# Layer 0 attention of a two-layer block: two-bank score slots and alternating value accumulators

## The diff under test

A slot holds two units instead of three (16 slots in a chunk), the ring 9 slots of 1024 instead of 6 of 1536, and the banks set free hold a second pair of accumulators: chunk m uses pair m % 2, so that its first value product waits for the emptying of chunk m-2 and no longer for that of chunk m-1. Within a slot, all score products with `kt` now come ahead of all those with `klow`.

```diff
 def chunk_slots_l0():
     units = [(j, par) for j in range(NT) for par in range(2)]
-    return [units[i:i + 3] for i in range(0, len(units), 3)]
+    return [units[i:i + 2] for i in range(0, len(units), 2)]
...
-    R0 = 6
+    R0 = 9
...
-            ring = sb(ps, f"c_ring_{s}", [128, R0 * 1536], BF16)
+            ring = sb(ps, f"c_ring_{s}", [128, R0 * 1024], BF16)
...
-            sl = [pt(ps, f"c_sl{i}_{s}", [128, 1536]) for i in range(2)]
-            po = [pt(ps, f"c_po{i}_{s}", [128, 512]) for i in range(2)]
+            sl = [pt(ps, f"c_sl{i}_{s}", [128, 1024]) for i in range(2)]
+            po = [[pt(ps, f"c_po{i}{par}_{s}", [128, 512]) for par in range(2)] for i in range(2)]
...
                                 if hi > 0:
                                     ins = tensor.matmul(dst[:, 0:hi], kt[p0:p0 + 64, g * T + j * 128:g * T + (j + 1) * 128],
                                                         slab[p0:p0 + 64, q0:q0 + hi], start=True, stop=True)
+                            for u, (j, par) in enumerate(cs[i]):
+                                p0 = 64 * par
+                                dst = sl[n % 2][:, u * 512:(u + 1) * 512]
+                                hi = max(0, min(512, (j + 1) * 128 - ck * 512))
                                 if hi < 512:
                                     ins = tensor.matmul(dst[:, hi:512], klow[g % 2][p0:p0 + 64, j * 128:(j + 1) * 128],
...
                             tensor.wait_ge(c.S('s_exp'), b['s_exp'] + v + 1)
-                            if i == 0 and m >= 1:
-                                tensor.wait_ge(c.S('o_ev'), b['o_ev'] + m)
+                            if i == 0 and m >= 2:
+                                tensor.wait_ge(c.S('o_ev'), b['o_ev'] + m - 1)
                             for u, (j, par) in enumerate(cs[i]):
-                                e0 = (v % R0) * 1536 + u * 512
+                                e0 = (v % R0) * 1024 + u * 512
...
-                                    ins = tensor.matmul(po[par][:, 0:hi], va[g % 2][:, v0:v0 + 128], ring[:, e0:e0 + hi],
+                                    ins = tensor.matmul(po[m % 2][par][:, 0:hi], va[g % 2][:, v0:v0 + 128], ring[:, e0:e0 + hi],
...
-                        r0 = (n % R0) * 1536
+                        r0 = (n % R0) * 1024
                         c.inc(scalar.activation(ring[:, r0:r0 + w], sl[n % 2][:, 0:w], AT.Exp, scale=0.125), 's_exp')
...
-                            vector.tensor_copy(slab[0:64, q0:q0 + 512], po[0][0:64, :])
-                            vector.tensor_copy(slab[64:128, q0:q0 + 512], po[1][64:128, :])
-                            vector.tensor_copy(zr[0:1, 0:512], po[0][64:65, :])
-                            vector.tensor_copy(zr[0:1, 512:1024], po[1][0:1, :])
+                            vector.tensor_copy(slab[0:64, q0:q0 + 512], po[m % 2][0][0:64, :])
+                            vector.tensor_copy(slab[64:128, q0:q0 + 512], po[m % 2][1][64:128, :])
+                            vector.tensor_copy(zr[0:1, 0:512], po[m % 2][0][64:65, :])
+                            vector.tensor_copy(zr[0:1, 512:1024], po[m % 2][1][0:1, :])
                             c.inc(vector.drain(), 'o_ev')
```

More of the change, by code:

```diff
@@ L720, in s_tensor @@
                                 if hi > 0:
-                                    ins = tensor.matmul(po[par][:, 0:hi], va[g % 2][:, v0:v0 + 128], ring[:, e0:e0 + hi],
+                                    ins = tensor.matmul(po[m % 2][par][:, 0:hi], va[g % 2][:, v0:v0 + 128], ring[:, e0:e0 + hi],
                                                         start=(j == 0), stop=(j == NT - 1), skip_group_check=True)
                                 if hi < 512:
-                                    ins = tensor.matmul(po[par][:, hi:512], va[g % 2][:, v0 + 192:v0 + 320],
+                                    ins = tensor.matmul(po[m % 2][par][:, hi:512], va[g % 2][:, v0 + 192:v0 + 320],
                                                         ring[:, e0 + hi:e0 + 512],
@@ L769, in s_vector @@
                                     e = band_at(g, par, j, ck, a)
-                                    r0 = (n % R0) * 1536 + u * 512
+                                    r0 = (n % R0) * 1024 + u * 512
                                     c.inc(vector.tensor_copy(ct[:, e:e + z - a], ring[:, r0 + a:r0 + z]), 'dg_sv')
```

## The program it belongs to

```python
idx = jnp.clip(pos[None, :] - pos[:, None], -MAX_REL, MAX_REL) + MAX_REL
rk2 = rel_k[idx]
rv2 = rel_v[idx]
attn1 = jnp.einsum('bhqd,bhkd->bhqk', q, k)
attn2 = jnp.einsum('bhqd,qkd->bhqk', q, rk2)
attn = jax.nn.softmax((attn1 + attn2) / scale, axis=-1)
w1 = jnp.einsum('bhqk,bhkd->bhqd', attn, v)
w2 = jnp.einsum('bhqk,qkd->bhqd', attn, rv2)
x = (w1 + w2).transpose(0, 2, 1, 3).reshape(B, S, E)
out = x @ Wo.T + bo
```

## The kernel as it stood

| what | value |
|---|---|
| time, median of 3 runs (lowest, highest) | 5977.46 us (5911.16, 6082.68) |
| the profiled execution, its own time | 5831.14 us |
| its span, slowest core | 5829.6 us |
| PE busy (whole span) | 4490.3 us, 77% |
| ACT busy (whole span) | 2295.5 us, 39% |
| DVE busy (whole span) | 2499.5 us, 43% |
| L741, exponentials of this stage | 704 instructions, 948.4 us; idle before them 232.3 us |
| L721 and L724, value products | 355.8 and 342.8 us; idle before them 49.0 and 108.6 us, ended by DVE's L783 |

### Profiler output for the unedited kernel

One profiled execution on the slowest core, in us unless ns is written; L12 is line 12 of the kernel. 1 busy time (PEld: TensorE's weight loads), 2 busy tenths in 40 slices (PEclk: granted clock), 3 DMA queues, 4 the chain that ended last, 5 costly groups with the idle time before them and its releaser, 6 DMA issues. The chain is left out here.

```text
span 5829.6 us, 65859 instructions; the slowest of 8 cores (5776.3 to 5829.6 us)
## 1 busy us (share of the span) xinstructions
PE 4490.3 (77%) x21986; PEld 1784.4 (31%) x21986; DVE 2499.5 (43%) x4379; ACT 2295.5 (39%) x2077; POOL 304.3 (5%) x530
## 2 busy tenths in 40 slices
PE   1002988887577887799997898888577888789999
PEld 0001442222332221244443342222233222244444
DVE  5685552222584222244443552222477222244444
ACT  0001357877034554122222347777123555222222
POOL 0021000000000000000000000000000000000000
PEclk7556989989787555899998998999788555799999
DMA  6997310000331000511114310000332000231111
GB/s 202 338 318 218 114 51 8 8 8 14 83 120 46 1 1 2 167 39 51 39 39 99 125 75 12 8 8 5 71 113 77 1 1 1 75 120 50 40 39 44
DMA packets 210740, 412.44 MB, mean 71 GB/s; under 512 B 84656, under 2 KB 123440, under 8 KB 205680
## 3 DMA queue, kind: packets, MB, share of 16 engines
q1 hardware_dynamic: 152432, 261.81, 14.5%
q0 software_dynamic: 57984, 146.41, 8.3%
HBM read 319.98 MB, written 117.54 MB: 75 GB/s over the span
## 5 line engine op out<-in xcount | busy, mean ns | idle before, releaser
L741 ACT ACTIVATE c_ring<-c_sl 128x1536 bf16<-128x1536 f32 (+1 forms) x704 | 948.4, 1418 | 232.3 <-PE c_sl L706 132.4
L1149 ACT ACTIVATE e_ring<-e_sl 128x1536 bf16<-128x1536 f32 (+3 forms) x400 | 530.7, 1331 | 452.4 <-PE e_sl L1120 450.7
L1134 PE MATMUL e_po<-e_ring,v1a 128*128 128x512 bf16 (+3 forms) x1280 | 501.6, 531 | 119.1 <-DVEq L1173 118.8
L1332 PE MATMUL f_pG<-f_wg,f_xq 128*128 128x512 fp8e4 x2048 | 490.0, 383 | 53.4 <-DMA f_wu<-h_wu 31.9
L1410 DVE SCALAR_TENSOR_TENSOR f_gu<-f_pU,f_sc,f_sg 128x512 f32<-128x512 f32 x256 | 192.3, 751 | 703.9 <-PE f_pU L1339 676.2
L1339 PE MATMUL f_pU<-f_wu,f_xq 128*128 128x512 fp8e4 x2048 | 483.9, 379 | 0.0
L1360 PE MATMUL f_pD<-f_wd,f_vT 128*128 128x512 fp8e4 x2048 | 450.4, 381 | 2.6 <-ACT f_vT L1382 2.6
L724 PE MATMUL c_po<-c_ring,c_va 128*128 128x512 bf16 (+3 forms) x1152 | 342.8, 381 | 108.6 <-DVEq L783 108.6
L1120 PE MATMUL e_sl<-uT 32*128 32x512 bf16 (+3 forms) x1280 | 394.0, 520 | 25.7 <-ACT e_ring L1149 11.7
L721 PE MATMUL c_po<-c_ring,c_va 128*128 128x512 bf16 (+3 forms) x1280 | 355.8, 359 | 49.0 <-DVEq L783 48.8
L1375 ACT ACTIVATE f_sg<-f_pG,f_sc 128x512 f32<-128x512 f32 x256 | 176.0, 688 | 421.4 <-PE f_pG L1332 421.4
(11 more groups left out here) (219 smaller groups left out, 5563.1 us busy)
## 6 DMA issues: line engine op xcount, KB each, us to landing
wq_t<-wgT SPq DMA_DIRECT2D x16, 2048.0 KB, 13.6
wq_t<-wuT SPq DMA_DIRECT2D x16, 2048.0 KB, 12.6
wq_t<-wdT SPq DMA_DIRECT2D x16, 2048.0 KB, 13.5
p_xt<-x SPq DMA_DIRECT2D x32, 512.0 KB, 4.7
a_xt<-x SPq DMA_DIRECT2D x32, 512.0 KB, 4.6
h_g<-a_gt POOLq DMA_DIRECT2D x32, 512.0 KB, 4.2
h_xb<-a_xt POOLq DMA_DIRECT2D x32, 512.0 KB, 3.0
m_gt<-h_g SPq DMA_DIRECT2D x32, 512.0 KB, 3.5
```

What stands on the lines that cost most here:

```text
L741: c.inc(scalar.activation(ring[:, r0:r0 + w], sl[n % 2][:, 0:w], AT.Exp, scale=0.125), 's_exp')
L1134: ins = tensor.matmul(po[par][:, q0:q0 + w], v1a[:, v0:v0 + 128], ring[:, e0:e0 + w], start=(j == 0), stop=(j == 4 * ck + 3), skip_group_c ...
L1149: c.inc(scalar.activation(ring[:, r0:r0 + w], sl[n % 2][:, 0:w], AT.Square), 's_exp')
L1332: ins = tensor.matmul(pG[ib % 2][:], xq[t % 2][:, k * 128:(k + 1) * 128], wg[:, k * INNER + ib * 512:k * INNER + (ib + 1) * 512], start=(k ...
```

## Measured

Change in run time: -4.3%.

| | before | after |
|---|---|---|
| time, median (lowest to highest) | 5944.31 us (5838.36 to 6082.68) | 5627.07 us (5622.48 to 5681.14) |
| ratio after / before | | 0.9574, 95% interval 0.9472 to 0.9676 |
| span of the profiled execution | 5829.6 us | 5623.2 us |
| the stage, second sequence, first to last exponential | 590.8 us | 486.7 us |
| of that a chunk (/ 32) | 18.5 us | 15.2 us |

Some executions, mostly of the kernel before but also the one of 5681.14 us after, ran with a lower clock on a die; the ratios and the times given for the experiments leave them out, which is why this ratio is not the quotient of the two medians.

What follows compares the result with a forecast made beforehand. ScalarE's exponentials were taken as the limit inside a chunk, with both engines stopping at its end. From 18.5 to 16.5 us a chunk, 2.0 us less for 64 chunks, saves 128 us: 5850 us, range 5770 to 5930.

Steps and rivals of the forecast that it cites:

- the time that it started from: Whole kernel before the change: 5977.46 us, from which the forecast's saving was taken to reach 5850 us.
- the time of a chunk after the change: Layer 0 attention: a chunk would take 16.5 us with a little idle time left, against 18.5 us before.
- the next chunk's value products would no longer wait: Chunk ends in layer 0 attention: two accumulator sets remove TensorE's wait for VectorE's emptying, 2.5 us a boundary.
- ScalarE would then work almost without a pause: Layer 0 attention: ScalarE's idle time at chunk ends, 3.6 us a chunk, would mostly go, leaving a little.
- a saving of 128: Layer 0 attention: 2.0 us less for each of 64 chunks on a core, 128 us in all.
- The 1.05 us: ScalarE in layer 0 attention: upper cost of one 1024-element exponential, by its row; sixteen take 16.8 us a chunk.
- the 0.99: ScalarE in layer 0 attention: lower cost of one 1024-element exponential, 1.40 - (1.455 - 1.051); sixteen take 15.9 us.
- Splitting a chunk into more exponentials: ScalarE's added work: sixteen 1024-element exponentials for ten of 1536 and one of 1024, 15.9 to 16.8 us against 15.0.
- TensorE's own work, estimated at 15 us a chunk: Layer 0 attention: TensorE's work per chunk, estimated from the steady slots, stays just below ScalarE's.
- The feared gap before each exponential: Shorter slots leave 0.31 us before each exponential: 21.8 us a chunk, 6188 us; slower by over 2% had chance 0.05.
- three products in 1.44 us: After a chunk's end: TensorE returns slow, three products taking 1.44 us against a usual 0.6 to 0.8.

## Looking back

### Why the prediction had the way right and the size too small

The mechanism was right; two terms of its sum were mis-sized, the time that it started from and the time of a chunk after the change. The forecast was that the next chunk's value products would no longer wait for the emptying of the only pair of accumulators, and that ScalarE would then work almost without a pause. Both came: TensorE's idle time before value products went from 157.6 us to 0.8, ScalarE's before exponentials from 232.3 us to 8.1. The main cause of the measured gain (4.3% by the ratio, 206 us or 3.5% between the profiled executions) is this stop at each chunk's end. With it put back alone (one pair of accumulators, two-unit slots kept) the stage took 627.1 us a sequence; with it in place as before 590.8; after the change 486.7. With the stop alone taken away from the kernel before, three-unit slots kept (both heads' products then share a bank, so that their values are mixed), the stage took 476.4 us and the kernel 5593.6 to 5610.2 us. The smaller slots bring nothing themselves: they cost 10.3 us a sequence where there is no stop, and 36 us where there is one. They are the means by which two pairs of accumulators fit into eight banks. The new order of the score products moved the stage by 0.4 us.

The first step that failed is the start of the sum. The forecast of 5850 us is 5977.46, the median of three runs of the kernel before, less a saving of 128. But the stage lengths and rows behind the saving come from the profiled execution, which took 5831.14 us. Other executions of the same kernel took as little as 5826.67 us. This step alone put the forecast 146 us too high, the larger part of the miss of 223 us: from 5831 the same saving gives 5703.

The second is the size of the saving, and in it one term, the time of a chunk after the change. It was put at 16.5 us, from sixteen exponentials at 0.99 to 1.05 us (15.9 to 16.8) with some idle time left. Measured were 15.2 us: sixteen at 0.944 (15.1) and 0.1 of idle. Over 64 chunks the 1.3 us are some 80 us, all of the difference between the forecast saving of 128 us and the 206 us that the spans show. The two errors do not cancel; both went the same way. With the measured saving, but the same start, the forecast would have been 5771 us.

The mistake was to take a record's length for the pace. The 1.05 us was the mean length of a record; the 0.99 came from the busy time over the count of the longer exponentials, 447.2 / 320 = 1.40 (less the difference between the two lengths), which mixes those that follow each other with those that start after a pause. In a row of exponentials the next one's record starts before the last one's ends; a lone one of 1024 elements is 1.02 us long, and two in a row take 1.94, so that the second costs 0.92. The kernel before showed this too, for 1536 elements: ten in a row took 13.56 us, which the forecast itself quoted, and where ScalarE had two full slots waiting at the start of the stage, the rows are these (start us, length us, engine, line, operation, count):

```profile
849.33 2.79 ACT L741 ACTIVATE c_ring<-c_sl 128x1536 bf16<-128x1536 f32 x2
852.41 1.45 ACT L741 ACTIVATE c_ring<-c_sl 128x1536 bf16<-128x1536 f32 x1 [0.29 <-PE c_sl L706]
```

And the kernel after, at the same point:

```profile
857.29 1.94 ACT L745 ACTIVATE c_ring<-c_sl 128x1024 bf16<-128x1024 f32 x2
859.56 1.02 ACT L745 ACTIVATE c_ring<-c_sl 128x1024 bf16<-128x1024 f32 x1 [0.33 <-PE c_sl L710]
```

2.79 - 1.45 = 1.34 us is the cost of one more exponential of 1536, against the 1.40 of the forecast; ten of 1.34 and one of 0.92 are 14.3 us, sixteen of 0.92 are 14.7. Splitting a chunk into more exponentials therefore costs ScalarE about 0.4 us, where the forecast set 0.9 to 1.8 (15.9 to 16.8 against 15.0).

The Trainium skill's page "ScalarE: Activation LUTs", section "What ACT_TABLE_LOAD costs", states 186 ns + 0.833 ns an element for an instruction with immediate scale and bias, as these are, and an overlap of about 93 ns between neighbours; by it a length of 1.04 us and a pace of 0.95 are estimated for 1024 elements. The length agrees (median 1.042 us), and the overlap is there, somewhat larger: the trace's pace is 0.92.

The forecast also set "TensorE's own work, estimated at 15 us a chunk" just below ScalarE's 16.5. In fact the two are level. With the band's score products left out, and nothing taken from ScalarE, the stage became 12.9 us shorter and the exponentials' pace went from 0.944 to 0.923 us: in slots with a band TensorE leads, with an exponential every 1.00 us against 0.92 in the others.

The feared gap before each exponential (0.31 us, 6188 us in all) did not come: ScalarE's idle time before 1024 exponentials was 8.1 us. It had been read at one place, behind a stop, just after TensorE had been at half its clock. Another stop of the kernel before, of the same 2.33 us, has no such gap; the clock did not fall there:

```profile
887.51 0.81 PE L724 MATMUL c_po<-c_ring,c_va 128*128 128x512 bf16 x3 [2.33 <-DVEq L783]
888.95 14.97 ACT L741 ACTIVATE c_ring<-c_sl 128x1536 bf16<-128x1536 f32 x11 [2.21 <-PE c_sl L698]
...
961.68 1.44 PE L724 MATMUL c_po<-c_ring,c_va 128*128 128x512 bf16 x3 [2.33 <-DVEq L783]
964.18 1.45 ACT L741 ACTIVATE c_ring<-c_sl 128x1536 bf16<-128x1536 f32 x1 [3.27 <-PE c_sl L698]
965.95 13.56 ACT L741 ACTIVATE c_ring<-c_sl 128x1536 bf16<-128x1536 f32 x10 [0.32 <-PE c_sl L706]
```

The two windows behind these stops have the granted clock after the busy times:

```profile
888.00:890.00 2.00, 2.00 (x11) 0.43 (x9) 0.00 (x0) 1.05 (x1) 0.85 (x2) 1.00 0.02 2
962.00:964.00 2.00, 2.00 (x6) 0.27 (x4) 0.00 (x0) 0.00 (x0) 0.96 (x2) 0.50 0.02 2
```

At 1.00 ScalarE stands idle 2.21 us, at 0.50 3.27 + 0.32 us.

What a stop costs is therefore more than its length. TensorE waited 157.4 / 62 = 2.5 us for VectorE at a boundary, but three-unit slots with and without the stop differ by (590.8 - 476.4) / 31 = 3.7 us. The rest is the slow return: a granted clock of 0.50 for some 3.4 us, behind some stops 6.8, which the forecast saw as three products in 1.44 us. In the kernel before the clock fell at 37 of the 62 boundaries between chunks (31 in each sequence), and a chunk took 19.45 us there; at the 25 others it took 17.13, only the wait of 2.27 us more than the 14.85 without a stop. At the third chunk of a pair of heads, with the same wait of 2.33 us each time, it took 17.20 us where the clock stayed and 18.61 to 20.10 where it fell. Over all 62 that is 2.5 us for the stop and 1.1 for the clock. With 1.37 us of the emptying left out the chunk became 2.0 us shorter, and the clock fell at 16 boundaries. The Trainium skill's page "TensorE: Matmul & The Clock Gate", section "Loop structure matters more than you think", marks a VectorE copy out of PSUM as not breaking TensorE's clock, in a loop whose next products follow immediately. That holds in the kernel after, where the copies run beside the products at 1.00; in the kernel before the products waited for the copies, and the clock fell at most stops.

### What to carry to other kernels

Where an accumulator is emptied while the producer waits, price the stop by all that it starves, the restart with a lower clock too, and compare with a variant in which only the wait is gone. Take a saving off the time of the execution that its rows come from, not off another run's. For a chain of instructions on one engine take the difference between two in a row and one alone, or busy time over count where no idle time and no other engine's pace is mixed in; the mean length of a record counts overlaps twice. Smaller slots may be worth their price when they set PSUM banks free; here that was all they did.

### What was not expected of the hardware

A wait of TensorE of 2.33 us (2.79 us between weight loads) came with 3.4 us at a granted clock of 0.50 in one place and with 1.00 throughout in another; the chunk took 18.62 us in the first and 17.20 in the second. With the emptying cut by 1.37 us, the clock fell at none of the 45 stops in which TensorE waited 0.7 to 0.9 us, and at 16 of the 17 in which it waited 1.1 to 2.4 us. An exponential's pace is almost in proportion to its elements: 0.92 us for 1024 and 1.34 for 1536, so that what is left as a fixed cost is about 0.1 us (0.92 - 2 x (1.34 - 0.92) = 0.08).
